# First attention layer of a graph network: a new order of the same work on VectorE, TensorE and ScalarE

## What was changed

Every instruction stays; only its place in the list of its engine changes. On VectorE the key comparison of the next turn and its first two messages go ahead of the last chunk's sums, statistics and moments, and elu 3 comes between the messages. On TensorE `heads` 2 moves to the end of the turn before, the first transposition goes ahead of `heads` 3, and `add_up` 3 moves behind the key row and the scores of the next turn; the four `add_up` then stand more evenly apart. On ScalarE `exp_h` 0 goes ahead of the copy of the turned rows, and copies for TensorE (`copy_g2`, `copy_xx`, `copy_agg`) go ahead of the exponentials or norms of the chunks.

```diff
--- before.py
+++ after.py
@@ -1073,16 +1073,17 @@
                 parts(2)
                 if more:
                     scores_of(turn + 1)
+                    same_keys(turn + 1, 0, turn + 2)
                 moments(2)
+                if more:
+                    message(turn + 1, 0)
+                elu(turn, 3)
+                if more:
+                    message(turn + 1, 1)
                 sums(3)
-                elu(turn, 3)
                 parts(3)
-                if more:
-                    same_keys(turn + 1, 0, turn + 2)
                 moments(3)
                 if more:
-                    message(turn + 1, 0)
-                    message(turn + 1, 1)
                     mean(turn + 1, 0)
 
             ahead_to_chunks(dve, layer1_first, layer1)
@@ -1439,27 +1440,27 @@
                 heads(turn, 0)
                 heads(turn, 1)
                 add_up(turn, 0)
+                heads(turn, 2)
 
             def layer1(turn, k, use):
                 more = k is not None
-                heads(turn, 2)
                 if more:
                     pe.wait_ge(rows_in[k], use * (32 * U) + 32 * U)
                     turn_x(turn + 1, 0, xs[:, k])
                 add_up(turn, 1)
+                turn_xx(turn, 0)
                 heads(turn, 3)
-                turn_xx(turn, 0)
-                if more:
-                    turn_x(turn + 1, 1, xd[:, k])
                 project(turn, 0)
                 add_up(turn, 2)
                 turn_xx(turn, 1)
-                add_up(turn, 3)
+                if more:
+                    turn_x(turn + 1, 1, xd[:, k])
                 project(turn, 1)
                 if more:
                     key_row(turn + 1, turn + 2)
                     pe.wait_ge(g2_ready, turn * U + (U + 2))
                     scores_of(turn + 1)
+                add_up(turn, 3)
                 turn_xx(turn, 2)
                 if more:
                     heads(turn + 1, 0)
@@ -1467,9 +1468,10 @@
                 project(turn, 2)
                 if more:
                     heads(turn + 1, 1)
+                    add_up(turn + 1, 0)
                 turn_xx(turn, 3)
                 if more:
-                    add_up(turn + 1, 0)
+                    heads(turn + 1, 2)
                 project(turn, 3)
 
             ahead_to_chunks(pe, layer1_first, layer1)
@@ -1700,42 +1702,42 @@
                     if i < old:
                         a_norm_of(turn + 1, w, i)
 
+                exp_h(turn, 0)
                 if more:
                     copy_xt(turn + 1, 0)
-                exp_h(turn, 0)
                 exps(0)
                 copy_agg(turn, 1)
                 exp_scores(turn, 3)
                 copy_xx(turn, 0)
                 norms(0)
                 exp_h(turn, 1)
+                copy_g2(turn, 0, w)
+                copy_slots_c(turn, w)
+                copy_agg(turn, 2)
+                exps(1)
+                copy_xx(turn, 1)
                 if more:
                     copy_xt(turn + 1, 1)
                     if not isinstance(turn, int) or turn + 3 < TURNS:
                         copy_slots_a(turn + 3, 1 - w)
-                copy_g2(turn, 0, w)
-                copy_slots_c(turn, w)
-                exps(1)
-                copy_agg(turn, 2)
-                copy_xx(turn, 1)
                 norms(1)
                 exp_h(turn, 2)
+                copy_g2(turn, 1, w)
                 exps(2)
                 copy_agg(turn, 3)
-                copy_g2(turn, 1, w)
                 exp_h(turn, 3)
-                exps(3)
                 if more:
                     exp_scores(turn + 1, 0)
                     exp_scores(turn + 1, 1)
+                copy_xx(turn, 2)
+                exps(3)
                 norms(2)
-                copy_xx(turn, 2)
                 copy_g2(turn, 2, w)
-                norms(3)
-                copy_xx(turn, 3)
                 if more:
                     copy_agg(turn + 1, 0)
                     exp_scores(turn + 1, 2)
+                copy_xx(turn, 3)
+                norms(3)
                 copy_g2(turn, 3, w)
                 if more:
                     a_rstd_of(chunk_of(turn + 1, many - 1) + 1, turn + 2, 1 - w, slice(0, many))
```

## The program it belongs to

```python
def gat_layer(x, W, a, src, dst, n_nodes, concat):
    h = x @ W
    s_src, s_dst = h @ a[:f], h @ a[f:]
    edge_e = exp(-leaky_relu(s_src[src] + s_dst[dst], 0.2))
    rowsum = segment_sum(edge_e, src)
    msg = segment_sum(edge_e[:, None] * h[dst], src)
    h_prime = msg / (rowsum[:, None] + 1e-16)
    return elu(h_prime) if concat else h_prime
...
heads = [gat_layer(x, W1[i], a1[i], src, dst, N, True) for i in range(8)]
h = gat_layer(concatenate(heads), W2, a2, src, dst, N, False)
h = where(no edge leaves the node, x, h)
x = layernorm(x + elu(h))
# then a message-passing layer on the edges, a two-layer network, layernorm
```

## Where the time went without the edit

| | before |
|---|---|
| median of 3 runs | 2070.92 us (2068.85 to 2075.27) |
| profiled execution: time, span | 2073.21 us, 2071.5 us |
| TensorE (PE) busy | 1426.2 us, 69% |
| VectorE (DVE) busy | 1468.3 us, 71% |
| ScalarE (ACT) busy | 1092.3 us, 53% |
| GpSimd (POOL) busy | 1119.0 us, 54% |
| mean granted clock of TensorE | 0.804 |

### Its profile

One profiled execution on the slowest core, in us unless ns is written; L12 is line 12 of the kernel. 1 busy time (PEld: TensorE's weight loads), 2 busy tenths in 40 slices (PEclk: granted clock), 3 DMA queues, 4 the chain that ended last, 5 costly groups with the idle time before them and its releaser, 6 DMA issues.

```text
span 2071.5 us, 35415 instructions
## 1 busy us (share of the span) xinstructions
PE 1426.2 (69%) x8172; PEld 1109.6 (54%) x8172; DVE 1468.3 (71%) x4838; ACT 1092.3 (53%) x2973; POOL 1119.0 (54%) x1051
## 2 busy tenths in 40 slices
PE   7777488888888888865555513333333379999998
PEld 3566366666666666654434313333333357777776
DVE  8777768888888888846556545555555458888887
ACT  0667357777776767733333311111111159999998
POOL 2366554444444444337777677777777633333332
PEclk9888689999998989975555556666666789999999
DMA  4577333333333333311111123333333346555563
GB/s 122 236 302 281 126 121 121 121 121 120 120 122 119 121 121 121 101 43 44 44 45 43 42 56 60 58 60 58 55 59 60 75 140 201 199 202 199 198 203 125
DMA packets 134719, 246.68 MB, mean 119 GB/s; under 512 B 33639, under 2 KB 47721, under 8 KB 131734
## 3 DMA queue, kind: packets, MB, share of 16 engines
q1 hardware_dynamic: 94678, 195.17, 27.4%
q0 software_dynamic: 40000, 51.04, 12.1%
HBM read 118.15 MB, written 123.17 MB: 116 GB/s over the span
## 4 chain that ended last, share of the span: by engine, by line
PE 37%; issue 20%; POOL 17%; DVE 14%; DMA 6%; ACT 4%; POOLq 1%; DVEq 0%; ACTq 0%; SPq 0%
PE pb L1544 8%; PE pb L1537 8%; POOL xs_room L795 5%; DMA meta_tab<-row_stage,move_idx 4%; POOL x_tab L752 4%; POOL agg_tab L809 4%; PE pb L1405 4%; PE pb L1518 3%; PE pb L1430 3%; PE pb L1530 2%; DVE a_stat L915 2%; POOL g L742 2%; PE pb L1423 2%; PE pb L1328 2%; POOL meta_tab L668 2%
## 5 line engine op out<-in xcount | busy, mean ns | idle before, releaser
L695 POOL DMA_INDIRECT xin<-in_x_dram,slots_a x200 | 208.1, 1041 | 281.6 <-issue 256.9
L1518 PE MATMUL pb<-hot,same 128*128 128x128 f32 x800 | 148.9, 371 | 286.2 <-DVE hot L1255 254.9
L1518 PEld LDWEIGHTS pb<-hot,same 128*128 128x128 f32 x800 | 144.4, 284 | 290.4 <-issue 290.4
L795 POOL DMA_INDIRECT xs_room<-x_tab,slots_d x200 | 196.1, 981 | 63.0 <-issue 61.2
L1544 PE MATMUL pb<-w2m,hid_room 128*128 128x128 f32 x1568 | 191.2, 275 | 0.8 <-DVE ar L1291 0.8
L1537 PE MATMUL pb<-agg,w1m 128*128 128x512 f32 x392 | 188.2, 603 | 1.3 <-ACT agg L1824 1.3
L1544 PEld LDWEIGHTS pb<-w2m,hid_room 128*128 128x128 f32 x1568 | 182.9, 192 | 1.5 <-DVE ar L1291 1.0
L809 POOL DMA_INDIRECT agg_tab<-xs_room,e_rows x100 | 157.7, 1577 | 37.8 <-issue 29.9
L1812 ACT COPY xs_room<-pb 128x512 f32<-128x512 f32 x25 | 14.7, 586 | 306.1 <-PE pb L1518 306.1
L668 POOL DMA_INDIRECT meta_tab<-row_stage,move_idx x100 | 100.5, 1005 | 125.8 <-DVE move_idx L952 60.7
L1600 ACT ACTIVATE ar<-ar,a_bias,a_rstd 128x128 f32<-128x128 f32 x392 | 161.1, 485 | 0.0
(11 more groups left out here) (226 smaller groups left out, 3837.7 us busy)
## 6 DMA issues: line engine op xcount, KB each, us to landing
g_tab<-same SPq DMA_DIRECT2D x23, 1105.0 KB
agg_tab<-same SPq DMA_DIRECT2D x29, 872.0 KB
ax<-in_x_dram SPq DMA_DIRECT2D x98, 256.0 KB, 3.0
x_tab<-ar SPq DMA_DIRECT2D x98, 256.0 KB, 2.1
ar<-agg_tab SPq DMA_DIRECT2D x98, 256.0 KB, 2.9
out_dram<-xin SPq DMA_DIRECT2D x98, 256.0 KB, 2.4
ax<-x_tab SPq DMA_DIRECT2D x50, 256.0 KB, 2.7
ae<-x_tab SPq DMA_DIRECT2D x48, 256.0 KB, 2.7
```

The source lines that it names most:

```text
L695: gp.indirect_dma_start(out=rows[:, k, j], out_offset=None, in_=x, in_offset=bass.IndirectOffsetOnAxis(ap=slots_a[:, k, j, c:c + 1], axis= ...
L795: gp.indirect_dma_start(out=rows[:, k, j], out_offset=None, in_=x1_tab, in_offset=bass.IndirectOffsetOnAxis(ap=slots_d[:, k, j, c:c + 1], ...
L1518: last = te.matmul(pb[k][0:P, j * D:(j + 1) * D], same4[:, k, i, j * P:(j + 1) * P], msg2[:, 0, i, 0:D], start=(i == 0), stop=(i == U - 1))
```

## Timing with the edit

The edit cost 1.7% of the run time.

| | before | after |
|---|---|---|
| median | 2069.89 us (2068.68 to 2075.27, 4 runs) | 2106.74 us (2104.63 to 2109.14, 4 runs) |
| ratio, 95% interval | | 1.0171 (1.0156 to 1.0186) |
| profiled execution: time, span | 2073.21, 2071.5 us | 2107.67, 2105.9 us |
| granted clock, 300 to 850 us | 0.92 | 0.94 |
| mean turn (VectorE's bias to the next bias, 20 turns) | 25.87 us | 27.29 us |

What follows compares the result with a forecast made beforehand. VectorE was taken to set the pace; new waits of 4.9 us against 3.4 returned gave +1.5 a turn, +36 us over 24 turns, plus +7 us for low clock: predicted 2112 us, range 2058 to 2152.

Steps and rivals of the forecast that it cites:

- +36 and +7 us: Whole kernel: +36 us from 1.5 us a turn over 24 turns at full clock, +7 us from the low clock.
- VectorE sets the pace: First attention layer: one turn follows another every 25.7 us, and VectorE sets that pace.
- its two old waits: VectorE, 2.7 us a turn ahead of the first mean and 0.68 ahead of elu 0: removal returns 3.4 us.
- the fourth sum waits for the second g2 copy and then for the scores: TensorE: copy only 0.8 us sooner, then scores 2.15, sum groups 1.8, copy 0.65; VectorE waits 2.3 us before fourth mean.
- The other new waits: VectorE: about 0.9 us ahead of sums 1 and elu 2, 1.2 for the bias, as ScalarE runs late behind exp_h 3.
- the cost at full clock: Each turn: new waits, with some lost joints, 4.9 us against 3.4 returned; +1.5 a turn, 24 turns, +36 us.
- The low clock: Fourth sum on TensorE after the scores: up to 1.8 us more a turn; half taken in a third of turns, +7 us.

## Review

### Why the prediction was right, and where its terms were off

The prediction was 2112 us, slower; measured were 2106.74, a ratio of 1.0171 (1.0156 to 1.0186). Its own terms, +36 and +7 us on 2070.92, make 2114.

**Main cause.** The kernel became slower because TensorE's fourth sum of a turn went behind the scores of the next turn. With that one step put ahead of the second projection again, behind the transposition whose copy ScalarE needs, and all the rest of the change kept, the kernel took 2031.22 us (before the change, too, the transposition stood ahead of the sum): the place of the sum costs 75.5 us, and the rest of the change gains 2.0% (0.9802, 0.9779 to 0.9825) on the kernel before. Moved alone in the kernel before (with only the g2 copy that the order needs), it made 2168.32 us of 2071. In the trace the cost is one wait of VectorE, ahead of the fourth mean: 3.14 us a turn with the change, none with the sum put back, and the turn is 27.29 against 24.22 us. Some 47 of the 75.5 us need no low clock: the turns at full clock took 25.99 us with the change and 24.04 with the sum put back, 1.95 us less, 24 times (an estimate from the two traces). The other 28 go with the low clock, whose long turns cost 1.30 us a turn with the change and 0.18 with the sum put back.

**That VectorE sets the pace, and that its two old waits go: right.** The prediction took 3.4 us of waits a turn from the profile before, ahead of the first mean and of elu 0. Both are absent with the change. Over 20 turns of the kernel before they were 2.53 and 0.67, 3.2 us. Their worth shows only with the sum put back: the turn is 24.22 us for 25.87. The whole could not be had, since small waits for the bias, a chunk's exponentials and a moment (0.55, 0.53, 0.15 us) take their place, and the turn has some 0.4 us more that no wait in the rows shows.

**That the fourth sum waits for the second g2 copy and then for the scores: right, and nearly to the number.** Forecast was a wait of 2.3 us ahead of the fourth mean; in the turns at full clock it was 2.08 us. The g2 copy came behind the norm, as the prediction said, but the scores began 1.2 us sooner in the turn than before the change, not 0.8 (at 11.0 to 11.2 us for 12.0 to 12.4). TensorE stood idle 1.25 us ahead of them, where the prediction had some 2. Its share was tried too: with the copy put ahead of the norm and exp_h 2, the scores began 1.1 us sooner, this wait was gone, and 20 us came back (2086.51 us). The rest of the cost then turned up as a wait of 1.1 us for exp_h 2 and later waits.

The Trainium skill, page "TensorE: Matmul & The Clock Gate", section "LDWEIGHTS (loading the stationary operand)", says that a load of the stationary operand costs by the columns of that operand and not by its rows. The trace agrees as far as it goes: with 128 columns, the 16 loads of the scores take 1.86 us and the four of a transposition 0.47, 0.12 each at full clock. In these steps every operand has 128 rows too, so the part on rows isn't shown here. The 16 passes of the scores have only 8 moving columns and take 1.95 us, as long as their loads. That so small a product is so long a step in the chain for its loads is read from these rows, and no run tests it.

**The other new waits: over-sized, the step that failed.** The prediction had 0.9 us ahead of a chunk's sums and elu 2, and 1.2 us for the bias, with ScalarE running late. Measured were 0.51 us (none at elu 2) and 0.55 us. With the 2.08 us for 2.3 these three terms came out 1.26 us a turn too large in the prediction. So the cost at full clock, +1.5 us a turn and +36 us in all, was nearly absent: the short turns took 25.99 us in the mean, and those of the kernel before 25.74 (18 of 20), so that it was about 0.25 us a turn, 6 us in all. ScalarE's tail was no cause either: with the last norm put back ahead of the copy the kernel took 2105.4 us, no change beyond the spread.

**The low clock: under-sized, the other half of the same miss.** The prediction gave it +7 us: half of 1.8 us in a third of the turns. In the trace 13 of 20 turns are long, by 2.0 us in the mean (27.99 against 25.99), which is 1.3 us a turn and 31 us in all (before, 2 of 20 turns were long, 0.13 us a turn). In a long turn shown by the trace the pairs of the fourth sum take 1.07 us for 0.60 and the wait is 4.22 us for 2.09. The two errors nearly cancelled, so the sum came out closer than its terms. That the clock is behind the long turns is shown for 17 of the 31 us: with TensorE's two longest idle stretches filled by matmuls that nobody reads, the kernel took 2089.45 us, the granted clock went from 0.94 to 0.97, and half of the turns were still long. For the other 14 us it is read from the granted clock of the turns and not shown by a run.

The Trainium skill, page "TensorE: Matmul & The Clock Gate", section "HAM oscillation — how this bites in real kernels", describes waits inside a loop after which the clock falls anew each time round. The trace agrees in part: the 13 long turns have their low clock in the scores or behind them, or behind the next wait, but in the 7 others, with the same wait of 1.25 us ahead of the scores and then one of 2.57 us, it stayed full (granted 1.00).

**What an average hid.** The granted clock of the stage was higher with the change (0.94 for 0.92), though the low clock cost more. Before, it fell behind the fourth sum, where in most turns it cost VectorE some 0.6 us (a wait of 2.8 us for 2.22) or nothing; now the sum itself often lies in it. With the sum put back the clock was 0.99.

### What to carry to other kernels

Even distances between steps of one kind on an in-order engine are no aim by themselves: ask of each step which step of another engine must pass before it, and who waits for its result next. A step moved behind one that waits for a third engine takes over that wait, and its work may fall into the low clock behind it: here the pairs of the sum took 1.07 us for 0.60 in the longest turns. When a step is put back, put it back to the exact place: one place earlier, ahead of the transposition that ScalarE waits for, the kernel took 2101.46 us; one place later, 2031.22.

### What the runs showed of the hardware that had not been expected

- Filling one idle stretch of TensorE didn't win any time (2107.88 us against 2106.74): the granted clock stayed full there and fell behind the next wait, of 2.57 us, where the heads took 1.91 us for 1.02. Only with both stretches filled did the time fall, to 2089.45 us.
- With the fourth sum put back, TensorE waited 2.2 us before the third projection in every turn, and only 0.13 us ahead of the scores. In 18 of 20 turns the clock stayed full, and the heads right behind that wait took 1.02 us. In two turns with the same waits it fell there, and the heads took 1.62 and 1.58 us. Neither that wait nor idle time ahead of the scores settles by itself whether the clock falls; what does is not shown here.
